# Layer 1 scores and maxima as fp32 row tiles in a new order of units, and the embedding products in merged groups behind the first scores

## The diff under test

- Queries and keys are kept as plain fp32 (`qT`, `kT`, without upper and lower parts). The block-diagonal copies, their clearing on ScalarE, the DMAs that fill them and the VectorE operations that made the lower parts are gone.
- `rough` and `scores` now work for a whole sequence: each head is an fp32 product over its own 32 partitions, and the four heads of a 128-feature chunk lie in four different row groups of the array and write to four different PSUM banks. Key offsets and maxima are added by bf16 products on 32 partitions.
- Maxima are turned and split for each sequence, not for each pair; `shift_copies` repeats them over all partitions first.
- The orders of TensorE, VectorE, ScalarE and GpSimd in layer 1 are new. `out_rows(2, 0)` goes before the last scores; the eight embedding products of layer 1 stand together behind the first pair's scores; `turn_y(2, 1)` stands between `turn_back(3, 0, ..)` and the last `times_v`.
- The ring of streamed weight pieces has 8 slots, not 5.

```diff
-RING = 5
+RING = 8
@@ tensor
-            def rough(p, n):
-                s, c, bank = n // C, n % C, chunk_bank[(n + 2) % 4]
...
-                nc.tensor.matmul(bank, pick_off[:], rows[:, 0, t0:t0 + T].unsqueeze(1).broadcast_to([P, HC, T]),
-                                 start=True, stop=False)
-                nc.tensor.matmul(bank, qT[:, 0, c, s, :], k_wide[:, :, c, s, :],
-                                 start=False, stop=True).then_inc(rough_done, 1)
+            def rough(p, s):
+                if s == 0:
+                    pe.wait_ge(k_read_out, C * (p + 1))
+                    pe.wait_ge(q_read_out, C * (p + 1))
+                else:
+                    pe.wait_ge(max_done, HC * (2 * p + s))
...
+                for j in range(HC):
+                    part = slice(j * DH, (j + 1) * DH)
+                    nc.tensor.matmul(head_bank[j], adds_key[part], key_parts[part, t0:t0 + T].unsqueeze(1).broadcast_to([DH, C, T]),
+                                     start=True, stop=False)
+                for c in range(C):
+                    for j in range(HC):
+                        part, at = each_head(c, j)
+                        last = nc.tensor.matmul(head_bank[j][:, at], qT[part, p, c, s, :], kT[part, p, c, s, :],
+                                                start=False, stop=(c == C - 1))
+                last.then_inc(rough_done, 1)
-            def scores(p, n):
...
-                for k, (ks, qs) in enumerate(((0, 0), (0, 1), (1, 0))):
-                    nc.tensor.matmul(bank, kT[:, ks, c, s, :], q_wide[:, :, qs, c, s, :],
-                                     start=(k == 0), stop=False)
-                for h in range(HC):
-                    r = s * H + c * HC + h
-                    last = nc.tensor.matmul(bank[:, h * T:(h + 1) * T], pick[:, r:r + 1].broadcast_to([P, T]), shift_rows[:],
-                                            start=False, stop=(h == HC - 1))
+            def scores(p, s):
+                pe.wait_ge(shift_split, 2 * p + s + 1)
+                if s == 0:
+                    pe.wait_ge(max_done, 2 * HC * (p + 1))
+                else:
+                    pe.wait_ge(exp_done, HC * (2 * p + s))
+                for c in range(C):
+                    for j in range(HC):
+                        part, at = each_head(c, j)
+                        nc.tensor.matmul(head_bank[j][:, at], kT[part, p, c, s, :], qT[part, p, c, s, :], start=True, stop=False)
+                    for j in range(HC):
+                        part, at = each_head(c, j)
+                        r = c * HC + j
+                        last = nc.tensor.matmul(head_bank[j][:, at], pick[part, r:r + 1].broadcast_to([DH, T]), shift_rows[part, s],
+                                                start=False, stop=True)
@@ tensor, the new order from the projections of unit 2 on
+            q1_part(0, 2)
+            turn_y(1, 0)
+            turn_y(1, 1)
+            q1_part(0, 3)
+            rough(0, 0)
+            v_rows(2, 0)
+            rough(0, 1)
+            turn_max(0, 0)
+            out_rows(1, 0)
+            scores(0, 0)
+            turn_max(0, 1)
+            out_rows(1, 1)
+            scores(0, 1)
+            for k in range(0, EC, 2):
+                embed(1, k)
+            turn_x(3, 0)
+            turn_x(3, 1)
+            v_rows(2, 1)
+            turn_embedding(1)
+            k1(1, 0)
+            for j in range(HC):
+                times_v(0, 0, j)
+            k1(1, 1)
+            turn_back(2, 0)
+            q1(1, 0)
+            q1(1, 1)
+            v_rows(3, 0)
+            turn_y(2, 0)
+            rough(1, 0)
+            v_rows(3, 1)
+            rough(1, 1)
+            turn_max(1, 0)
+            for j in range(HC):
+                times_v(0, 1, j)
+            turn_max(1, 1)
+            scores(1, 0)
+            turn_back(2, 1)
+            out_rows(2, 0)
+            scores(1, 1)
+            for j in range(HC):
+                times_v(1, 0, j)
+            turn_back(3, 0, 0)
+            turn_back(3, 0, 1)
+            turn_y(2, 1)
+            for j in range(HC):
+                times_v(1, 1, j)
+            turn_back(3, 1, 0)
+            turn_back(3, 1, 1)
+            out_rows(2, 1)
@@ vector, the new order of layer 1 from the first pair's read-out on
...
             y_read_out(2, 0)
+            v_read_out(3, 0)
+            z_form(2, 0)
+            u_form(2, 0)
+            u_lower(2, 0)
+            for j in range(HC):
+                maxima(1, 0, j)
+            copy_maxima(1, 0)
+            v_read_out(3, 1)
+            maxima(1, 1, 0)
+            split_shift(1, 0)
+            for j in range(1, HC):
+                maxima(1, 1, j)
+            copy_maxima(1, 1)
+            split_shift(1, 1)
             y_read_out(2, 1)
+            out_add(2, 0)
             z_form(2, 1)
             u_form(2, 1)
             u_lower(2, 1)
             y_read_out(3, 0, 0)
```

More of the change, by code:

```diff
@@ L106, in build @@
     cols_dram = dram("cols", [P, NCOLS])
-    rows_dram = dram("rows", [4, 2, D])
+    rows_dram = dram("rows", [3, 2, D])
+    key_row_dram = dram("key_row", [1, SEQS * T])
     mask_cols_dram = dram("mask_cols", [P, SEQS], I32)
@@ L237, in v_bank, with max_bank @@
         def v_bank(u, s):
-            return bank_t[:, 1] if layer(u) == 1 and s == 1 else bank_a[:, s]
-        max_bank = bank_b[0:2 * H, 0, 0:P]
+            if layer(u) == 0:
+                return bank_a[:, s]
+            return bank_t[:, 1 - s if u == PAIRS else s]
+        def max_bank(p, s):
+            if (p, s) == (1, 1):
+                return bank_y[:, 0, 0:T]
+            return bank_t[:, 1, s * T:(s + 1) * T]
         def q_bank(p):
@@ L505, in _ @@
             root(3, 1)
+            lower(1, OW, 0)
             v_mask(0, 1)
-            lower(1, OW, 0)
+            lower(1, OW, 1)
             y_root(2, 0)
-            y_root(2, 1)
-            lower(1, OW, 1)
             bias_res(3)
@@ L761, in _ @@
             u_upper(1, 1)
-            q_upper(0, 1)
+            for j in range(HC):
+                expose(0, 0, j)
+            x_norm(3, 0)
+            expose(0, 1, 0)
+            expose(0, 1, 1)
+            x_norm(3, 1)
+            expose(0, 1, 2)
+            expose(0, 1, 3)
             copy_embedding(1)
-            x_norm(3, 0)
-            x_norm(3, 1)
             x_scale(3)
             x_upper(3)
-            for n in range(2 * C):
-                expose(0, n)
-                if n == C:
-                    upper(1, OW, 0)
-                if n == C + 1:
-                    yT_copy(2, 0)
+            upper(1, OW, 0)
+            k_out(1, 0)
+            upper(1, OW, 1)
+            k_out(1, 1)
+            yT_copy(2, 0)
+            q_out(1, 0)
+            q_out(1, 1)
+            y_norm(2, 0)
+            tanh(2, 0)
+            u_upper(2, 0)
             yT_copy(2, 1)
-            y_norm(2, 0)
-            k_upper(1, 0)
-            k_upper(1, 1)
-            q_upper(1, 0)
+            for j in range(HC):
+                expose(1, 0, j)
             y_norm(2, 1)
-            upper(1, OW, 1)
-            q_upper(1, 1)
-            for n in range(2 * C):
-                expose(1, n)
-                if n == 1:
-                    tanh(2, 0)
-                    tanh(2, 1)
-                if n == 3:
-                    u_upper(2, 0)
-                    u_upper(2, 1)
-                if n == C + 1:
-                    yT_copy(3, 0, 0)
-                    yT_copy(3, 0, 1)
+            for j in range(HC):
+                expose(1, 1, j)
+            yT_copy(3, 0, 0)
+            yT_copy(3, 0, 1)
+            tanh(2, 1)
+            u_upper(2, 1)
             yT_copy(3, 1, 0)
@@ L947, in v_rows @@
                     pe.wait_ge(k_shifted, k_count(u, s))
-                else:
-                    pe.wait_ge(klo_done, C * pair(u) + 2 * s + 2)
                 if (u, s) == (0, 0):
@@ L955, in v_rows @@
                 if (u, s) == (2, 1):
+                    pe.wait_ge(emb_copied, 2)
+                if (u, s) == (3, 0):
+                    pe.wait_ge(v_read, 2 * PAIRS + 2)
+                if (u, s) == (3, 1):
                     pe.wait_ge(emb_read, 4)
                 upper_rows(v_bank(u, s), VW, s, x_hi)
-                if layer(u) == 0 or s == 0:
-                    v_rows_end(u, s)
+                v_rows_end(u, s)
             def v_rows_end(u, s):
@@ L1016, in turn_y @@
                 last.then_inc(y_turned, 1)
-            def out_begin(u, s):
-                pe.wait_ge(uhi_done, tail_count(u, s))
-                if pair(u) == 0 and s == 0:
-                    weights_ready(pe, layer(u), OW)
-                for c in range(C // 2):
-                    for w in (w_hi, w_lo):
-                        nc.tensor.matmul(out_bank(u, s), u_hi[:, s, c, :], w[:, OW, c, :], start=(c == 0 and w is w_hi), stop=False)
-            def out_end(u, s):
-                for c in range(C // 2, C):
-                    for w in (w_hi, w_lo):
```

(133 more changed lines are left out.)

344 lines of the change are left out of this document (130 added, 214 removed).

## The program it belongs to

```python
xn = layer_norm(x, norm_w, norm_b)
q = (xn @ q_w + q_b).reshape(Bx, Tx, H, -1)
k = (xn @ k_w + k_b).reshape(Bx, Tx, H, -1)
att = jnp.einsum('bnhl,bmhl->bnmh', q, k)
att = att + (1.0 - mask) * -1000000.0
att = jax.nn.softmax(att, axis=2)
v = ((xn @ v_w + v_b) * src_mask[:, :, None]).reshape(Bx, Tx, H, -1)
y = jnp.einsum('bnmh,bmhl->bnhl', att, v).reshape(Bx, Tx, Dx)
scale, shift = jnp.split(silu(emb) @ emb_w + emb_b, 2)      # emb: 1024 wide, emb_w: 1024 x 1024
h = layer_norm(y, sb_norm_w, sb_norm_b) * (1.0 + scale) + shift
return x + silu(h) @ out_w + out_b
```

## Where the time went without the edit

| | before |
|---|---|
| time, median of 3 runs | 174.73 us (174.72 to 175.21) |
| span of the profiled execution, slowest core | 174.1 us |
| spans of the 8 cores | 172.5 to 174.1 us |
| TensorE busy | 166.2 us (95%) |
| VectorE busy | 120.9 us (69%) |
| ScalarE busy | 87.7 us (50%) |
| GpSimd busy | 60.9 us (35%) |
| TensorE share of the chain that ended last | 79% |

### Its profile

How to read it: one execution, slowest core, us unless ns; L and a number is a source line. 1 busy time by engine, 2 the same in 40 slices (tenths; PEclk the granted TensorE clock), 3 DMA queues, 4 the chain that set the end, 5 groups by cost and what they waited for, 6 DMA issues and landing times.

```text
span 174.1 us, 4192 instructions; the slowest of 8 cores (172.5 to 174.1 us)
## 1 busy us (share of the span) xinstructions
PE 166.2 (95%) x1364; PEld 134.3 (77%) x1364; DVE 120.9 (69%) x279; ACT 87.7 (50%) x140; POOL 60.9 (35%) x99
## 2 busy tenths in 40 slices
PE   5989999999999998799999999999999999999993
PEld 5879866768988877699777577677999777678783
DVE  5579999875688988798498497801282688707793
ACT  3869928268565375861443030864426003862450
POOL 6300197940399626160621320214212920201100
PEclk9999988889999999999999999999999999999999
DMA  3898996957633520258677940000005460000006
GB/s 88 257 302 247 290 312 201 296 204 275 211 120 122 146 99 0 91 150 295 192 261 234 224 133 0 4 0 4 0 4 121 90 152 0 4 2 4 2 0 241
DMA packets 7135, 23.40 MB, mean 134 GB/s; under 512 B 1221, under 2 KB 1477, under 8 KB 6858
## 3 DMA queue, kind: packets, MB, share of 16 engines
q1 hardware_dynamic: 6536, 22.04, 41.5%
q10 hardware_dynamic: 578, 1.10, 2.1%
HBM read 18.94 MB, written 1.05 MB: 115 GB/s over the span
## 4 chain that ended last, share of the span: by engine, by line
PE 79%; DVE 9%; issue 4%; DMA 3%; POOL 1%; ACT 1%; DVEq 0%; SPq 0%; ACTq 0%; POOLq 0%
PE bank_a L880 10%; PE bank_b L880 7%; PE bank_t L1085 5%; PE bank_b L1161 4%; PE bank_a L1161 4%; PE bank_a L838 4%; DMA res<-x 3%; PE bank_y L1048 2%; PE bank_b L838 2%; PE bank_t L838 2%; DVE yz L1509 2%; PE bank_a L843 2%; PE bank_t L901 2%; PE bank_a L901 2%; PE bank_y L1015 1%
## 5 line engine op out<-in xcount | busy, mean ns | idle before, releaser
L445 POOL TENSOR_TENSOR w_lo<-raw,w_hi 128x512 fp32r<-128x512 f32 x18 | 24.0, 1357 | 35.4 <-ACT w_hi L528 22.1
L528 ACT CAST w_hi<-raw 128x1024 fp32r<-128x1024 f32 x15 | 15.2, 1045 | 3.3 <-PE bank_a L892 3.3
L880 PE MATMUL bank_a<-xT_hi,w_hi 128*128 128x256 f32 x48 | 12.6, 295 | 1.0 <-DVE xT_hi L1357 1.0
L880 PE MATMUL bank_a<-xT_hi,w_lo 128*128 128x256 f32 x48 | 12.0, 282 | 0.0
L647 ACT ACTIVATE prob<-bank_a,score_off 128x512 f32<-128x512 f32 x8 | 5.4, 688 | 13.0 <-PE bank_a L1165 13.0
L416 POOL TENSOR_TENSOR y_rstd<-y_moments,eps 128x1 f32<-128x1 f32 x8 | 1.5, 189 | 28.3 <-DVE y_moments L1495 28.3
L451 POOL TENSOR_TENSOR v<-v,cols_sb 128x512 f32<-128x512 f32 x4 | 4.2, 1041 | 20.7 <-DVE v L1425 20.7
L1509 DVE TENSOR_SCALAR yz<-bank_y,film 128x128 f32<-128x128 f32 x26 | 8.7, 401 | 3.4 <-PE bank_y L1015 3.0
L880 PEld LDWEIGHTS bank_a<-xT_hi,w_hi 128*128 128x128 f32 x48 | 9.1, 190 | 2.3 <-issue 2.2
L431 POOL TENSOR_TENSOR res<-res,wide_rows 128x512 f32<-128x512 f32 x8 | 10.5, 1337 | 0.0
L809 PE MATMUL bank_a<-ident 128*128 128x128 f32 x56 | 8.7, 327 | 1.9 <-POOL ident L461 1.9
(11 more groups left out here) (272 smaller groups left out, 478.5 us busy)
## 6 DMA issues: line engine op xcount, KB each, us to landing
raw<-stream SPq DMA_DIRECT2D x32, 512.0 KB, 5.7
q_wide<-qT SPq DMA_DIRECT2D x8, 256.0 KB, 4.5
wide_rows<-wide ACTq DMA_DIRECT2D x2, 512.0 KB, 5.1
k_wide<-kT SPq DMA_DIRECT2D x8, 128.0 KB, 2.8
out<-res SPq DMA_DIRECT2D x3, 256.0 KB, 2.2
res<-x SPq DMA_DIRECT2D x2, 256.0 KB, 4.6
res<-x SPq DMA_DIRECT2D x1, 512.0 KB, 12.0
out<-res SPq DMA_DIRECT2D x2, 128.0 KB, 2.1
```

The costliest lines, as they stand in the source:

```text
L445: nc.gpsimd.tensor_tensor(out=w_lo[:, m, 2 * h + j], in0=raw[:, slot_of(i), j * D:(j + 1) * D], in1=w_hi[:, m, 2 * h + j].bitcast(F32), op ...
L528: nc.scalar.copy(w_hi[:, m, 2 * h:2 * h + 2].rearrange("p c d -> p (c d)"), raw[:, slot_of(i)]).then_inc(w_upper, 1)
L880: return nc.tensor.matmul(out, w[:, m, c, f * P:(f + 1) * P], x[:, c].rearrange("p s t -> p (s t)"), start=start, stop=stop)
```

## Expected

The prediction took TensorE to bound the kernel where the change acts. Its sum was 174.7 - 16.2 (TensorE work) + 7 (waits) + 6.5 (longer end) + 0.5 (moved work) = 172.5 us, between 167 and 177.

## Measured

Change in run time: +5.1%.

| | before | after |
|---|---|---|
| time, median of four runs | 174.97 us (same chip) | 184.0 us (183.95 to 184.21) |
| ratio to the kernel before | 1 | 1.051 (95% interval 1.048 to 1.054) |
| span of the profiled execution, slowest core | 174.1 us | 182.7 us |
| TensorE busy | 166.2 us (95%) | 155.0 us (85%) |
| TensorE share of the chain that ended last | 79% | 41% |

The account below looks back on a forecast made before the run.

Parts of the forecast that it names:

- the saving of 16.2 us: TensorE in layer 1's scores: 23.4 us of work removed, 7.2 us added for four sequences, so 16.2 us less.
- The removed 23.4 us: TensorE's old scores in layer 1: 16 groups at 0.47 us rough and 0.99 us exact, 23.4 us gone.
- sixteen fp32 column tiles took 0.57 us: Basis for the added scores: if row tiles overlap as well, a sequence costs about 0.57 + 0.57 us plus 0.65 us.
- 7 us of waits before the last scores: TensorE waits: about 1 us last queries, 2 us first pair's maxima, 3.5 us second pair, 0.5 us elsewhere.
- the 0.5 us that I had for elsewhere: TensorE waits outside the last queries, the first pair's maxima and the second pair: 0.5 us of the 7 us.
- The end grows by 6.5 us: After the last scores: four exponentials and finishing unit 2 precede VectorE's last unit, some 6.5 us on top of 19 us.
- The strongest way to the other side: Row tiles do not overlap: 128 products cost 14 us, not 4.6, half hidden in waits; 177 us. Slower overall: 0.26.
- 7 + 6.5 + 0.5 = 14 us: Time coming back: 7 us TensorE waits, 6.5 us longer end, 0.5 us work moved across the last scores.

## Looking back

### Why the prediction was wrong

I forecast 172.5 us, faster, and measured 184.0 us, 5.1% slower. The main cause is the end of the kernel, above all the new order of the work there: from the last scores to the end the changed kernel needs 28.3 us, the kernel before 19.0 us. With nothing but that end reordered (TensorE turns the second sequence of unit 2, the first pair in layer 1, earlier, and VectorE reads out the first sequence of unit 3, the second pair, between the z, u and lower part of unit 2's second) the kernel took 180.5 us, 1.027 times the kernel before and not 1.051. With the second pair's maxima moved ahead as well (and one embedding pair, which gave nothing) it took 178.2 us, 1.014. The row tiles were the same in both, so some 3.7 of the 5.1% are order. (The ratios were taken at different times, each with the kernel before beside it; the intervals are 1.048 to 1.054 and 1.008 to 1.019.)

The step of the forecast that failed most is the saving of 16.2 us, which was 12.5 us. With that term right and all others as forecast the sum is 176.2 us and not 172.5 us, slower than the kernel before. What comes back in waits, at the end, in half speed and through GpSimd was forecast at 14 us and came to some 21 us.

Point by point:

- **TensorE loses 16.2 us: mis-sized.** The removed 23.4 us were right. The added work was put at 1.8 us for a sequence and measured 2.7 us (1.2 rough, 1.5 exact), 10.8 and not 7.2 us in all, so the saving is 12.5 us (23.36 - 10.84). The failed step is "sixteen fp32 column tiles took 0.57 us": the row had sixteen records, but an fp32 product leaves two, so these were eight products (with that alone put right the added work would have been 11.7 us, an estimate). That row tiles overlap was right: four run in each 0.11 us step. The Trainium skill, TensorE: Matmul & The Clock Gate, section Part 3: Packing small matmuls, says that small matmuls on different tiles of the array run concurrently; the trace agrees.
- **7 us of waits before the last scores: near.** The trace has 8.5 us: 1.4 for the last queries and 3.1 before the second pair's second `rough`, close to the 1 and 3.5 forecast; 0.4 and not 2 us at the first pair's maxima; 1.8 and 0.6 us for ScalarE copies and 1.1 us for the second pair's last maxima, beside the 0.5 us that I had for elsewhere. The Trainium skill, TensorEngine Tiling (Array Packing), section Performance Considerations, warns that tiling speeds up TensorE but not the reading of PSUM, which can become the bottleneck. The trace agrees in so far as TensorE waits for VectorE's maxima before `rough`; but with the maxima moved ahead of VectorE's other work, 3.1 us of that wait were down to 0.2 us and 1.5 us came back later, so about half was order.
- **The end grows by 6.5 us: mis-sized, 9.3 us.** The mechanism was right: 7.6 us come between the last scores and the read-out of unit 3, 4.8 us of them VectorE's work on unit 2 and 2.8 us the four exponentials, the copies and the products with v behind the last scores. With the order changed, VectorE began the read-out at 158.8 and not at 163.6 us, though its last scores ended 0.4 us later. Of the other 1.7 us the clock has 1.5 us.
- **The clock: left out.** After waits of 3.1 us before the second pair's second `rough` and of 2.6 us before the last transposes, the next bursts are granted 0.55, mostly 1.2 GHz. One costs about 0.9 us (2.1 and not 1.2 us), the other 1.5 us (eight output products in 3.60 and not 2.08 us). Which wait is paid for is not settled: a wait of 2.4 us between the two was followed by full speed on seven of eight cores. With 46 idle fp32 products put into three waits the two slow bursts ran at full speed, but the burst behind the 2.4 us wait ran at half speed on all eight cores, and the time rose to 1.072 times the kernel before. The Trainium skill, TensorE: Matmul & The Clock Gate, section Part 1: The HAM clock gate, describes a fall to 1.2 GHz on an idle TensorE; the trace agrees in so far as every slow burst named here lies behind a wait.
- **GpSimd's new work: left out.** Seven operations for the key offsets (7.7 us) stand ahead of the first normalization of layer 0's output, which comes 1.2 us later than in the kernel before; TensorE is 0.8 us late at 86.5 us. With them moved away TensorE was 2.8 us earlier at 67 us (0.6 us of it from ahead of the edit), but the whole kernel took 1.067 times the kernel before and not 1.051, as the new place collided with VectorE. What they cost the whole kernel is not shown.
- **The strongest way to the other side** was named as row tiles that do not overlap. They do. Its price was mis-sized as well: 0.11 us is the step of a record, so without overlap the 128 products would have cost 28 us and not 14 (an estimate). The other side came through the end, the clock and a smaller saving.

The corrected sum, in spans: 174.1 - 12.5 + 8.5 (waits) + 1.3 (half speed before the last scores, an estimate) + 0.8 (GpSimd) + 1.3 (work moved ahead of the last scores: output products 2.75 and an embedding pair 1.0 in, times_v 2.0 and a turn 0.4 out) + 9.3 = 182.8 us, beside 182.7 us measured. The order's effect, forecast at 7 + 6.5 + 0.5 = 14 us, measured 8.5 + 9.3 + 1.3 = 19.1 us, and the clock before the last scores and GpSimd add 2.1 us.

What stays open: the last 1.4%. Row tiles fill all four banks, so four exponentials (2.6 us) stand behind the last scores, and on the slowest core of every run some burst is at half speed; no run took these away. Nor was the old way of making the scores run in the new order, or the ring of 5 put back.

### What to carry to other kernels

When TensorE work is taken out of a kernel where TensorE hardly waits, ask for each engine what stands between the last large burst and the end: the part ahead of it can only shrink until the next engine's chain shows, and the part behind it is paid in full. Do not let the finishing of one unit stand in front of the read-out of the next on the engine that ends the kernel. And before a duration is divided by a count, compare the count of records with the count of products in the code.

### What the runs showed of the hardware

- An fp32 matrix product is two records, each 128-column one stepping at 0.11 us on the full array; a product of fp32r parts is one record, and so is a transpose. Twenty fp32 identity products were 40 records and 4.5 us.
- Four 32-row fp32 tiles in four row groups and four banks step as one: 16 products of 128 columns in 0.9 us.
- TensorE at half speed was seen behind waits of 1.7 to 3.1 us, but not behind each: eight 512-column products took 3.60 and not 2.08 us behind waits of 1.2 and 2.6 us, and 2.08 us behind a wait of 2.5 us alone, on the slowest core once VectorE took the maxima first. When a wait was removed or filled, another burst became slow: the twelve output products behind an unchanged wait of 2.4 us took 3.0 us on seven of eight cores in the changed kernel, 4.0 to 4.6 us on all eight with the waits beside it filled, and 4.2 to 4.6 us on all eight with the 3.1 us wait ahead of it removed.
- VectorE operations with two SBUF inputs are held up by GpSimd: 1.77 and not 0.69 us for 128x512 while a 1.28 us GpSimd operation ran, 2.06 and not 1.22 us for 128x1024. The Trainium skill, SBUF — State Buffer, section SBUF: two separate sides, calls the port pair that both share an exclusive lock on which the later one blocks when the VectorE operation has two SBUF inputs and the GpSimd operation reads SBUF. The rest of GpSimd's 1.28 us (1.22 us) plus 0.69 us is 1.91 us, near the 1.77 us measured, so the trace agrees.
